# A block sum by accumulating DMA, and x and the stores behind the matrix

### What does this kernel compute?

```python
h = jnp.maximum(_layernorm(x), 0.0)
x = x + quantised_gnn(h, adj, ...)       # 2048 x 512, adj 2048 x 2048
h = jnp.maximum(_layernorm(x), 0.0)
s = (adj + adj.T) * 0.5 + I              # symmetrised adjacency
d = where(deg > 0, deg ** -0.5, 0)       # deg: row sums of s
x = x + adj @ (d[:, None] * s * d[None, :]) @ h
```

### What does the change do?

The sum for the units 7 and 13 (block X22) is no longer made by VectorE from stage_t and stage_a; a DMA on GpSimd's queue adds the block (1, 0) of the matrix to stage_t as soon as unit 5 (or 11) has read the pair. The other accumulating DMAs of GpSimd's queue are put in another order: those for unit 9 come ahead of the additions of x. On SyncE's queue the stores of the first half come after the loads of x_12 and of unit 10's blocks, and one wait for VectorE's sums is gone.

```diff
@@ SyncE
             for p in range(PAIRS):
                 sp.wait_ge(block_lo, 6 * PAIRS + p + 1)
-                sp.wait_ge(block_summed, PAIRS + p + 1)
                 load_pair("a2", 0, 1, 1, p)
             for p in range(PAIRS):
                 sp.wait_ge(block_lo, 7 * PAIRS + p + 1)
                 load_pair("a1", 0, 0, 1, p)
+            sp.wait_ge(merged, 6)
+            sp.dma_start(x_12, turned_rows(x_t, 0, 1, 1)).then_inc(x_t_loaded[1], 16)
+            for p in range(PAIRS):
+                sp.wait_ge(block_lo, 9 * PAIRS + p + 1)
+                load_pair("a2", 1, 1, 1, p)
             sp.wait_ge(x_added[0], 16)
             sp.dma_start(turned_rows(out_t, 1, 1, 0), kept_5[0]).then_inc(stored_first, 16)
             sp.wait_ge(x_added[1], 16)
             store_quarter(kept_11[0], 0, 0, 0)
             sp.wait_ge(x_added[2], 16)
             store_quarter(kept_3[0], 0, 1, 0)
-            sp.dma_start(x_12, turned_rows(x_t, 0, 1, 1)).then_inc(x_t_loaded[1], 16)
-            for p in range(PAIRS):
-                sp.wait_ge(block_lo, 9 * PAIRS + p + 1)
-                load_pair("a2", 1, 1, 1, p)
             sp.wait_ge(x_added[3], 16)
             store_quarter(kept_7[0], 1, 0, 0)
             sp.wait_ge(stored_first, 16)
             sp.dma_start(x_11, turned_rows(x_t, 0, 0, 1)).then_inc(x_t_loaded[0], 16)
             for p in range(PAIRS):
                 sp.wait_ge(block_lo, 10 * PAIRS + p + 1)
-                sp.wait_ge(block_summed, 3 * PAIRS + p + 1)
+                sp.wait_ge(block_summed, 2 * PAIRS + p + 1)
                 load_pair("a2", 1, 0, 1, p)
@@ GpSimd
+            def to_last_of_sum(c, p):
+                pool.wait_ge(block_lo, PAIRS * {0: 5, 1: 11}[c] + p + 1)
+                add_pair("a1", 1, 0, c, p)
+            for p in range(PAIRS):
+                to_last_of_sum(0, p)
+            for p in range(PAIRS):
+                pool.wait_ge(block_summed, PAIRS + p + 1)
+                add_pair("a2", 1, 1, 1, p)
             pool.wait_ge(merged, 4)
             add_x_to(kept_5[0], 1, 1, 0)
             pool.wait_ge(merged, 5)
             add_x_to(kept_11[0], 0, 0, 1)
             pool.wait_ge(merged, 6)
             add_x_to(kept_3[0], 0, 1, 2)
-            for p in range(PAIRS):
-                pool.wait_ge(block_summed, 2 * PAIRS + p + 1)
-                add_pair("a2", 1, 1, 1, p)
-                if p == 1:
-                    pool.wait_ge(merged, 7)
-                    add_x_to(kept_7[0], 1, 0, 3)
+            pool.wait_ge(merged, 7)
+            add_x_to(kept_7[0], 1, 0, 3)
+            for p in range(PAIRS):
+                to_last_of_sum(1, p)
@@ ScalarE, block_hi_pair
-                elif u == 3:
-                    act.wait_ge(a1_added[p], 16)
+                elif u in (3, 7, 13):
+                    act.wait_ge(a1_added[p], 16 * {3: 1, 7: 2, 13: 3}[u])
@@ VectorE, in unit 6 (and the same in unit 12)
             block_lo_pair(6, 0)
-            sum_pair(0)
             block_lo_pair(6, 1)
-            sum_pair(1)
             take_unit(5, kept_6[0], kept_11[0], ALU.subtract)
             block_lo_pair(6, 2)
-            sum_pair(2)
             dve.wait_ge(merged, 2)
             merge(kept_7[0], kept_6[0], kept_7[0], ALU.add)
             block_lo_pair(6, 3)
-            sum_pair(3)
```

More of the change, by code:

```diff
@@ L586, in block_hi_pair @@
                     act.wait_ge(a2_added[p], 16 * {2: 1, 9: 2}[u])
-                elif u == 3:
-                    act.wait_ge(a1_added[p], 16)
+                elif u in (3, 7, 13):
+                    act.wait_ge(a1_added[p], 16 * {3: 1, 7: 2, 13: 3}[u])
                 else:
-                    act.wait_ge(block_summed, PAIRS * {5: 0, 7: 1, 8: 2, 11: 3, 13: 4}[u] + p + 1)
+                    act.wait_ge(block_summed, PAIRS * {5: 0, 8: 1, 11: 2}[u] + p + 1)
                 if u == 0 and p == 0:
```

### Where does the old version spend its time?

One profiled execution on the slowest core, in us unless ns is written; L12 is line 12 of the kernel. 1 busy time (PEld: TensorE's weight loads), 2 busy tenths in 40 slices (PEclk: granted clock), 3 DMA queues, 4 the chain that ended last, 5 costly groups with the idle time before them and its releaser, 6 DMA issues.

```text
span 505.5 us, 6639 instructions
## 1 busy us (share of the span) xinstructions
PE 484.5 (96%) x2119; PEld 377.0 (75%) x2119; DVE 359.5 (71%) x501; ACT 246.4 (49%) x388; POOL 83.3 (16%) x149
## 2 busy tenths in 40 slices
PE   6999999999997999999999999999999998879997
PEld 2467777788885888888888888887877776657765
DVE  6898886557667976556757755288888797527895
ACT  3687786776696565431131321136754433324331
POOL 3654520112502230000000000015100013200000
PEclk9999999999999999999999999999999999989999
DMA  8967569999998765654564666549935369988004
GB/s 262 364 216 277 195 211 256 317 332 256 227 238 314 223 222 172 211 198 169 184 230 167 207 204 211 200 110 220 229 117 168 120 183 250 262 245 258 14 12 156
DMA packets 43511, 106.20 MB, mean 210 GB/s; under 512 B 4064, under 2 KB 6112, under 8 KB 43488
## 3 DMA queue, kind: packets, MB, share of 16 engines
q1 hardware_dynamic: 38992, 97.27, 59.2%
q0 software_dynamic: 4352, 8.39, 9.3%
q10 hardware_dynamic: 144, 0.26, 0.1%
HBM read 101.71 MB, written 4.19 MB: 210 GB/s over the span
## 4 chain that ended last, share of the span: by engine, by line
PE 79%; DVE 6%; DMA 6%; ACT 1%; issue 1%; POOL 0%; SPq 0%; ACTq 0%; DVEq 0%
PE bank L1338 54%; PE bank L1423 22%; DMA stage_t<-in_adj_t 3%; DMA stage_a<-in_adj_t 3%; DVE w_lo L890 2%; PE bank L1309 2%; DVE stage_t L895 1%; ACT w_hi L597 1%; DVE w_lo L810 1%; PE bank L1298 1%; DVE x_sb L903 0%; DVE stage_t L831 0%; ACT w_hi L546 0%; DVE wgt L903 0%; DVE sup L899 0%
## 5 line engine op out<-in xcount | busy, mean ns | idle before, releaser
L1338 PE MATMUL bank<-moving,w_hi 128*128 (+1 forms) x768 | 259.8, 393 | 3.7 <-DVE w_lo L810 2.9
L1338 PE MATMUL bank<-moving,w_lo 128*128 (+1 forms) x512 | 199.7, 390 | 0.0
L1338 PEld LDWEIGHTS bank<-moving,w_hi 128*128 128x128 f32 x768 | 143.9, 188 | 37.6 <-DVE w_lo L810 3.7
L1423 PE MATMUL bank<-w_hi,moving 128*128 128x512 f32 x448 | 141.8, 398 | 8.9 <-DVE w_lo L890 8.9
L810 DVE TENSOR_TENSOR w_lo<-stage_t,w_hi 128x640 fp32r<-128x640 f32 (+3 forms) x78 | 80.7, 1034 | 82.9 <-ACT w_hi L546 82.7
L546 ACT ACTIVATE w_hi<-stage_t 128x640 fp32r<-128x640 f32 (+2 forms) x79 | 69.8, 884 | 127.1 <-PE bank L1338 120.7
L1338 PEld LDWEIGHTS bank<-moving,w_lo 128*128 128x128 f32 x512 | 96.2, 188 | 19.0
L1423 PEld LDWEIGHTS bank<-w_hi,moving 128*128 128x128 f32 x448 | 81.9, 189 | 33.8 <-DVE w_lo L890 14.0
L1423 PE MATMUL bank<-w_lo,moving 128*128 128x512 f32 x224 | 88.3, 394 | 0.0
L597 ACT ACTIVATE w_hi<-stage_a 128x1024 fp32r<-128x1024 f32 x28 | 29.7, 1061 | 54.1 <-PE bank L1423 37.9
L890 DVE TENSOR_TENSOR w_lo<-stage_a,w_hi 128x1024 fp32r<-128x1024 f32 x28 | 34.3, 1224 | 26.5 <-ACT w_hi L597 26.4
(11 more groups left out here) (107 smaller groups left out, 353.7 us busy)
## 6 DMA issues: line engine op xcount, KB each, us to landing
stage_t<-in_adj_t SPq DMA_DIRECT2D x40, 512.0 KB, 3.9
stage_a<-in_adj SPq DMA_DIRECT2D x32, 512.0 KB, 4.8
stage_a<-in_adj_t SPq DMA_DIRECT2D x28, 512.0 KB, 4.8
stage_t<-in_adj_t SPq DMA_DIRECT2D x32, 320.0 KB, 4.4
stage_a<-in_adj SPq DMA_DIRECT2D x16, 448.0 KB, 5.3
stage_t<-in_adj_t SPq DMA_DIRECT2D x16, 384.0 KB, 5.2
stage_a<-in_adj SPq DMA_DIRECT2D x16, 384.0 KB, 4.9
x_sb<-in_x SPq DMA_DIRECT2D x16, 256.0 KB, 5.1
```

Source lines behind the costliest of these rows:

```text
L1338: mm = nc.tensor.matmul(bank[:, t % BANKS, :], w[:, i * P:(i + 1) * P], mov, start=(first and m == 0), stop=(last and m == len(passes) - 1))
L1423: mm = nc.tensor.matmul(bank[:, 2 * (u % 4) + m, :], w, mov, start=(k == 0 and i == 0), stop=(k == 7 and i == 2))
```

### What were the times without the change?

| What | Value |
|---|---|
| Profiled execution, its span | 507.28 us, 505.5 us |
| TensorE matmul busy | 484.5 us (96%) |
| VectorE, ScalarE, GpSimd busy | 359.5, 246.4, 83.3 us |
| TensorE idle ahead of the units' matmuls, all on VectorE's low part | 8.9 us, in 9 waits, the longest 3.4 us |
| Mean granted clock of TensorE | 0.997 of full speed |
| One sum of two block pairs on VectorE | 1.22 us |

### What did the forecast say?

TensorE was taken to bound the last 126 us, idle 8.9 us in nine waits. Terms 3.3 + 3.35 + 1.7 + 0.68 + 0.85, about 9.9 us at most, less about 1 us, gave 499.8 us, range 497.5 to 504.5.

### Did it help?

Run time went down by 1.7%.

The changed kernel takes 500.47 us (median of four runs, 499.81 to 502.43) against 508.92 us: a ratio of 0.9832, 95% interval 0.9803 to 0.9861. That is 8.45 us, against 8.7 us forecast.

A forecast was written before the change was run, and what follows sets the result against it.

The forecast's parts named there:

- The long waits: Units 8 and 9: TensorE's waits of 3.3 and 3.35 us, behind slow transfers, go when matrix blocks come first.
- unit 9's reason: Unit 9: its accumulating transfer, 14.55 us, would land in 7.5 us; 7 us less lead covers the 3.35 us wait.
- The clock: After the long wait: the granted clock fell from 2.4 to 1.2 GHz for a while; 1.7 us returns.
- The short waits: Units 6 and 12: eight sums taken from VectorE remove waits of 0.68 and 0.85 us, with a few tenths beside.
- The extra transfers: Eight added accumulating transfers of 512 KB, about 2.95 us of all engines each, issued about 20 us ahead, expected in time.
- The way to the other side: Saturated engines delay unit 7's transfers and loads for units 8 to 10 and 12: 514 us; slower by over 1%, 0.04.
- waits that remain: TensorE waits expected to be left after the change: about 1 us taken off the summed gain.

### Why was the prediction right?

The main cause of the gain is the order of the transfers: with the additions of x and the stores of the first half behind the blocks of the matrix, those blocks reach units 8 and 9 in time (the product with adj is fourteen units of 48 matmuls, 0 to 13, each on one block). With the order of the two queues alone changed the kernel took 503.81 us against 509.05, and in the traces the time from the first unit's first matmul to the end of the span fell from 171.5 to 165.4 us, 6.1 of the 9.3 us that the whole change gave there. The sums that VectorE no longer makes gave the other 3.2 us (165.4 to 162.2); alone they gave 2.3 us there, and the kernel with that part alone took 505.33 us. The split is read from one trace of each kernel; the intervals of the measured times overlap.

- *The long waits go.* The prediction put 3.3 us of waits before the matmuls of unit 8 and 3.35 us in unit 9 on transfers that share the DMA engines with the additions of x and the stores. Both went as forecast, but for 1.15 us in unit 8. For unit 8 the reason held. Its loads are on SyncE's queue and the additions of x on GpSimd's, and the median time to landing of the four was 7.3 us before, 4.6 us without the additions of x and 3.8 us in the change; with only the stores moved back it was 9.8 us, and the waits grew to 4.48 us. So the additions slowed them from another queue. The Trainium skill ("DMA: Bandwidth & Descriptors", "Queues, rings and completion order") says that each DMA engine takes turns between the queues that have work for it; the traces agree in so far as the loads of one queue were slower beside the transfers of another, 7.3 against 4.6 us.
- *Half of unit 9's reason was missing.* The prediction had the transfer to unit 9 shorten from 14.55 to 7.5 us, 7 us less. In the change the same transfer took 11.2 us, 3.4 us less. Another 3.0 us came from its place in GpSimd's own queue, which the prediction did not price: behind the fourth addition of x it was issued 3.3 us after VectorE's sum was done, ahead of it 0.3 us after. Together that is 6.4 us, near the forecast by a different route. Either part was enough for the 3.36 us wait: without the additions of x the transfer still took 13.1 us but was issued in time, and with only the stores late it took 9.5 us though issued late; TensorE waited in neither.
- *The clock.* About 1.7 us were expected back from the fall of the granted clock after unit 9's long wait. Before, it was 0.94 and 0.89 in the two ten-microsecond windows from 440 us on, that is 0.06 and 0.11 of ten microseconds, 1.7 us together; after the change it is 1.00 in each window from 330 to 470 us. With the sum alone moved the 3.18 us wait stayed, and so did the fall (0.95 and 0.88).
- *The short waits.* VectorE's lag in units 6 and 12 was put at 1.53 us and was 1.86 us in five waits; all five went as soon as the sums were moved, with the order or without. This term was sized too low: on top of the order the sums gave 3.2 us, 1.9 of them in idle time that the trace lists. Most of the rest is what a stop costs beside its idle time, 0.27 us, of which 0.16 us lie inside the busy time of the matmul before it and 0.11 us in the first pair behind it, 0.73 and not 0.62 us. For the four stops that are gone (eight with the order alone, four with the change) that is 1.1 us.
- *The extra transfers come in time.* Eight accumulating transfers were added, expected to be early enough. They land in 9.8 us, and no wait in the trace after is for them. The way to the other side had the loads late and the stores in the way of unit 12's (its 514 us are 508.5 + 3 + 1.7 = 513.2 us by its own terms). Unit 12's loads did take 7.9 to 13.0 us, against 4.5 to 5.0 before, but there TensorE did not wait; in unit 10 it did.
- *What was given back.* About 1 us was taken off for waits that remain. It was 2.2 us: 1.15 us in unit 8, and in unit 10 0.36 and 0.68 us, new waits on a load that takes 10.33 us beside the additions of x and the stores, which were moved there. The crowding was moved to where it costs less; it was not removed.

The forecast was 8.7 us (9.9 at most, less about 1); the medians differ by 8.45 us. That they are so near is in part luck: the waits that remain were 1.2 us more than was taken off, and the five stops fewer gave 1.35 us beside their idle time, which the sum did not have.

### What carries over to other kernels?

Where a wait ends on a transfer that takes far longer than the same transfer takes elsewhere in the trace, look for what else was on the DMA engines then and has no deadline; putting that behind the transfers that do have one is worth a try, and what it then collides with is part of the price (1 us in unit 10 here). Look at other queues too: here plain loads of one queue were slowed by the accumulating transfers of another. Look at the transfer's own queue as well: one that is ready stands behind whatever its engine's program waits for first, 3.3 us here. Work taken off an engine that lags pays in full only where the next wait is not for a transfer: with the sum alone moved, 0.55 of the 0.67 us saved ahead of the units that wait for DMA came back as longer waits there. And count stops as well as idle time: here each cost about 0.27 us more than its idle time showed.

### What did the runs show of the hardware that was not expected?

The part of the program ahead of the change, which is the same in all six kernels, ended between 334.0 and 337.5 us in the profiled executions, a spread as large as the smaller effects measured here. Hardly any of it comes from the first 25 us, though they ran at a granted clock of 1.00 in the profile before and at 0.85 and 0.88 in that after: in the chain that ended last the matmuls reach 142.45 us before and 142.60 us after. Then a load of the matrix in that chain took 7.77 us and 8.96 us, TensorE was idle for 2.9 us and 4.1 us, and the ten microseconds from 160 us on ran at 1.00 and 0.88. The windows of the kernel before (columns as above):

```profile
150.00:160.00 10.00, 7.11 (x32) 5.54 (x31) 6.34 (x7) 7.11 (x16) 2.68 (x1) 1.00 1.01 348
160.00:170.00 10.00, 9.92 (x43) 7.44 (x42) 9.62 (x14) 5.70 (x8) 1.00 (x2) 1.00 0.73 240
```

The same two of the kernel after, with 40 matmuls started in the ten microseconds from 160 us on and not 43:

```profile
150.00:160.00 10.00, 5.93 (x24) 4.55 (x23) 5.10 (x7) 6.75 (x16) 1.61 (x1) 0.95 0.98 329
160.00:170.00 10.00, 10.00 (x40) 8.04 (x40) 9.62 (x14) 4.65 (x7) 1.72 (x2) 0.88 0.67 222
```

Where two variants of this kernel differ by less than one per cent, the time of the stretch that was changed says more than that of the whole execution.
